# Layer 0: run sums of a block as one product of 128 rows, in place of per-tile products with same-destination matrices

**Trace summary.** The page is one execution under the profiler, slowest core; times in us unless marked ns, Lnnn a source line. Parts: engine busy times, 40 slices in busy tenths (PEclk is TensorE's granted clock), DMA queues, the critical chain, the costliest instruction groups (busy, mean ns, idle before and its releaser), DMA issues.

```text
span 4323.1 us, 86569 instructions
## 1 busy us (share of the span) xinstructions
PE 3360.8 (78%) x31445; PEld 2758.9 (64%) x31445; DVE 3221.4 (75%) x6328; ACT 2085.6 (48%) x6017; POOL 2168.8 (50%) x2554
## 2 busy tenths in 40 slices
PE   1399988879999925277745788858799999779995
PEld 1155555546555514277745687845799999769995
DVE  5488877757777744799957878767666666779997
ACT  2366655546666613499954567630322222144443
POOL 0377788858888740166722200000455555458883
PEclk7699999979999958588877899979899999989998
DMA  4677777778888720100002211123344444313332
GB/s 95 215 206 213 213 204 204 207 158 233 226 229 228 208 66 1 42 13 13 13 10 81 88 44 40 47 87 130 112 122 125 125 129 122 90 65 127 127 128 67
DMA packets 387384, 524.58 MB, mean 121 GB/s; under 512 B 85571, under 2 KB 315269, under 8 KB 386815
## 3 DMA queue, kind: packets, MB, share of 16 engines
q1 hardware_dynamic: 332799, 354.60, 27.7%
q0 software_dynamic: 54144, 164.25, 14.2%
HBM read 407.61 MB, written 111.07 MB: 120 GB/s over the span
## 4 chain that ended last, share of the span: by engine, by line
PE 36%; DVE 21%; POOL 21%; ACT 8%; issue 8%; DMA 3%; SPq 2%; DVEq 0%; POOLq 0%; ACTq 0%
POOL arena_a L1200 16%; PE psum L3721 5%; POOL arena_c L1238 4%; PE psum L3737 4%; PE psum L3672 4%; PE psum L3670 4%; PE psum L3037 4%; ACT arena_c L2981 3%; PE psum L3637 2%; PE psum L3696 2%; DVE arena_a L3217 2%; PE psum L3719 2%; PE psum L3309 2%; PE psum L3668 2%; DVE msg_parts L3459 1%
## 5 line engine op out<-in xcount | busy, mean ns | idle before, releaser
L1200 POOL DMA_INDIRECT arena_a<-src_table,src_tix x808 | 834.9, 1033 | 428.1 <-issue 386.2
L3441 POOL TENSOR_SCALAR node_hot<-arena_c 128x128 fp32r<-128x128 f32 x575 | 366.4, 649 | 905.0 <-DVE arena_c L3329 569.6
L3459 DVE SCALAR_TENSOR_TENSOR msg_parts<-psum,msg_parts 128x512 fp32r<-128x512 f32 (+2 forms) x644 | 425.1, 660 | 259.2 <-ACT msg_parts L3608 226.6
L3159 POOL TENSOR_SCALAR node_hot_dst<-arena_c 128x128 fp32r<-128x128 f32 x587 | 382.7, 669 | 123.4 <-DVE arena_c L3563 67.9
L3608 ACT ACTIVATE msg_parts<-psum 128x512 fp32r<-128x512 f32 (+2 forms) x325 | 186.4, 574 | 520.4 <-PE psum L3672 520.4
L3670 PE MATMUL psum<-arena_c,arena_a 128*128 128x128 bf16 x3675 | 406.4, 220 | 0.0
L3672 PE MATMUL psum<-arena_c,arena_a 128*128 128x128 bf16 x3675 | 406.4, 220 | 0.0
L3037 PE MATMUL psum<-arena_a,arena_c 128*128 128x150 f32 x1800 | 293.0, 333 | 102.9 <-ACT arena_c L2984 102.9
L3037 PEld LDWEIGHTS psum<-arena_a,arena_c 128*128 128x128 f32 x1800 | 287.4, 227 | 106.3 <-ACT arena_c L2984 106.3
L1394 ACT ACTIVATE arena_a<-arena_a 128x128 f32<-128x128 f32 x808 | 239.1, 297 | 198.6 <-DVE arena_a L1882 198.3
L3668 PE MATMUL psum<-src_tix,arena_a 128*128 128x128 bf16 x1225 | 272.4, 222 | 70.9 <-DVE arena_a L3345 37.2
(11 more groups left out here) (599 smaller groups left out, 10043.6 us busy)
## 6 DMA issues: line engine op xcount, KB each, us to landing
y_rows<-arena_c SPq DMA_DIRECT2D x101, 576.0 KB, 4.3
arena_a<-bucket_rows SPq DMA_DIRECT2D x150, 384.0 KB
arena_b<-near_keys SPq DMA_DIRECT2D x101, 252.0 KB
arena_a<-bucket_rows SPq DMA_DIRECT2D x50, 448.0 KB
arena_a<-bucket_lists SPq DMA_DIRECT2D x25, 896.0 KB
pair_counts<-arena_c SPq DMA_DIRECT2D x25, 800.0 KB
arena_a<-bucket_lists SPq DMA_DIRECT2D x25, 704.0 KB
arena_a<-src_table,src_tix POOLq DMA_INDIRECT x808
```

The source lines that it names most:

```text
L1200: e.indirect_dma_start(out_, None, table, bass.IndirectOffsetOnAxis(ap=idx, axis=0)).then_inc(sem, 16)
L3159: return e.tensor_scalar(node_hot3[at % RING_H][:, i, :], iota_row, dst_lo[:, b, t:t + 1], None, ALU.is_equal)
L3441: return e.tensor_scalar(node_hot[at % RING_M][:, i, :], iota_row, src_lo[:, b, 2 * k + j:2 * k + j + 1], None, ALU.is_equal)
L3459: e.scalar_tensor_tensor(out=to[:, 1, 0:nt, :], in0=bank[at % 4][:, 0:nt * P].rearrange("p (t f) -> p t f", f=P), scalar=0.0, in1=to[:, 0, ...
```

**Timings so far.**

| what | value |
|---|---|
| time, median of 3 runs | 4316.32 us (4314.59 to 4318.32) |
| profiled execution: its own time, its span | 4324.9 us, 4323.1 us |
| granted TensorE clock, mean | 0.886 |
| busy share of the span: PE, DVE, ACT, POOL | 78%, 75%, 48%, 50% |
| chain that ended last: largest line | POOL, the gathers of source rows (L1200), 16% |
| DMA: bytes, mean rate | 524.58 MB, 121 GB/s |
| stores to `y_rows` in layer 0 | 101 of 576.0 KB, 4.3 us from issue to landing |
| 1100 to 1300 us: PE, DVE, ACT, POOL busy | 186.5, 156.8, 132.4, 161.7 us |
| 1100 to 1300 us: DMA share, granted clock | 0.81, 1.00 |

**Task.**

```python
q_dst = Q[dst] + rel_q[edge_type].reshape(-1, H, DH)
k_src = K[src] + rel_k[edge_type].reshape(-1, H, DH)
v_src = V[src] + rel_v[edge_type].reshape(-1, H, DH)
...
euclid = jnp.sum(q_dst * k_src, axis=-1) / np.float32(np.sqrt(DH))
...
man_dist = jnp.linalg.norm(m[src] - m[dst], axis=-1)[:, None]
hyp = -hyp_beta[None, :] * man_dist * decay
logits = alpha * euclid + (1.0 - alpha) * hyp
seg_max = jax.ops.segment_max(logits, dst, num_segments=n)
ex = jnp.exp(logits - seg_max[dst])
denom = jax.ops.segment_sum(ex, dst, num_segments=n)
attn = ex / denom[dst]
agg = jax.ops.segment_sum(v_src * attn[..., None], dst, num_segments=n).reshape(n, D)
out = agg @ Wo + bo
```

**Change tried.** Destinations of a block span few nodes, so each run of a block gets one of 128 output rows: rows 0 to 111 for the destination modulo 112 (`RES`), for the edges of a run that crosses from one tile into the next a row of its tile (112 to 119), and rows 120 to 127 repeat the run that ends each tile. VectorE works the row numbers out once, ahead of the loop, in columns in SBUF (`row_col`, `last_col`, `first_col`), and in each block compares them with row numbers (`row_no_w`), all from SBUF. The eight products of a block are accumulated in one bank, ScalarE copies 128x144 out once, and two small stores go to `run_sums` and `last_sums`. The products that spread the destinations over the partitions, their loads and the stores of edge rows are gone from the loop. The maxima are sent through the same product, on the first edge of a run only.

```diff
@@ -52,6 +52,9 @@
 TIME_PARTS, WEIGHT_PARTS = (0, 0, 0, 1, 1, 2), (0, 1, 2, 0, 1, 0)
 NDEC = len(TIME_PARTS) + 3 * NET
 WIN = P - NET
+RES = P - 2 * TPB
+RES_ALL = RES + TPB
+ROUND = 8388608.0
...
@@ -994,9 +1012,17 @@
                         sp_l0_loads(e, j - 1, True)
                 if 0 <= n - 1 < NBLK:
                     sp_load_runs(e, n - 1, H, 0)
-                    sp_load_keys(e, n - 1, dst_hl, 0)
                 if n >= 3:
-                    sp_store_sums(e, 0, n - 3, 0)
+                    sp_store_runs(e, n - 3)
+            for s in range(2):
+                e.wait_ge(g.d_last[s], 16 * turns_a_layer(s, 2))
+            sp_last_rows(e, 0, 1, 1, last_sums)
+
+        def sp_store_runs(e, k):
+            s = k % 2
+            e.wait_ge(g.sums_out, 4 * (k + 1))
+            e.dma_start(run_sums[k * RES_ALL:(k + 1) * RES_ALL, :], sums_w[s][0:RES_ALL, :]).then_inc(g.d_y[s], 16)
+            e.dma_start(last_sums[k * TPB:(k + 1) * TPB, :], sums_w[s][RES_ALL:P, :]).then_inc(g.d_last[s], 16)
...
         def pool_l0_windows(e):
+            e.iota(row_no_w, [[1, P]], base=0, channel_multiplier=0, allow_small_or_imprecise_dtypes=True).then_inc(g.consts_ready, 1)
             positions = pool_positions(e, True)
             for n in range(NBLK + 3):
                 next(positions, None)
@@ -1229,6 +1261,7 @@
                         pool_gather(e, GS[n % RING][:, t, :], src0, src_tix[:, n * TPB + t:n * TPB + t + 1], g.d_gs[n % RING])
                 elif n - 2 < NBLK:
                     pool_w_distances(e, n - 2)
+            pool_end_rows(e, 0, 1, 1, run_sums, run_ix)
...
+        def pool_end_rows(e, L, phase, layers, table, ix):
+            YE = rows_of(L)[0]
             for s in range(2):
                 e.wait_ge(g.d_y[s], lane_base(s, 2, layers, 16))
             e.wait_ge(g.dve_through, phase)
             for b in range(NB):
-                pool_gather(e, YE[:, b, :], y_rows[L], end_ix[:, b:b + 1], g.d_nodeg)
+                pool_gather(e, YE[:, b, :], table, ix[:, b:b + 1], g.d_nodeg)
+
+        def pool_join(e, L, j, phase, layers):
+            CE = rows_of(L)[1]
+            if L:
+                pool_end_rows(e, L, phase, layers, y_rows[L], end_ix)
...
             e.wait_ge(g.pick_ready, k + 1)
             e.activation(pick_w[s][:, :, :], pick_w[s][:, :, :], ACT.Relu, bias=1.0, scale=-1.0).then_inc(g.pick_made, 1)
 
+        def act_run_sums(e, k):
+            s = k % 2
+            e.wait_ge(g.sums_pe, 4 * (k + 1))
+            if k >= 2:
+                e.wait_ge(g.d_y[s], 16 * (k // 2))
+                e.wait_ge(g.d_last[s], 16 * (k // 2))
+            e.activation(sums_w[s], bank[SUM_BANKS_W[s]][:, 0:WMAX], ACT.Copy).then_inc(g.sums_out, 4)
+
...
@@ -1435,8 +1482,6 @@
                     act_w_high(e, n + 1)
                 if b1:
                     act_w_squares(e, i1, 0)
-                if b3:
-                    act_sums(e, i3, D + H, 0, 0, y_stored(i3, 0), SUM_BANKS_W)
...
                     e.activation(tlog[s2][:, 2, :], tlog[s2][:, 0, :], ACT.Exp).then_inc(g.exp_rows, 1)
                 if b3:
-                    act_sums(e, i3, D + H, 1, 0, y_stored(i3, 0), SUM_BANKS_W)
+                    act_run_sums(e, i3)
                 if b1:
                     act_w_squares(e, i1, 1)
                 if b2:
                     e.wait_ge(g.max_cols, i2 + 1)
                     if i2 >= 2:
                         e.wait_ge(g.sums_pe, 4 * (i2 - 1))
-                        e.wait_ge(g.d_y[s2], 16 * (i2 // 2))
-                    e.activation(msg[s2][:, :, D:D + H], v3(bank[6][:, 2 * P:2 * P + R]), ACT.Copy).then_inc(g.exp_ready, 1)
-                    e.activation(ybuf[s2][:, :, D + H:D + 2 * H], v3(bank[6][:, P:P + R]), ACT.Copy).then_inc(g.max_copied, 1)
-                if b3:
-                    act_sums(e, i3, D + H, 2, 0, y_stored(i3, 0), SUM_BANKS_W)
-                if b3:
-                    act_sums(e, i3, D + H, 3, 0, y_stored(i3, 0), SUM_BANKS_W)
+                        e.wait_ge(g.gs_used, i2 - 1)
+                    e.activation(msg_w[s2][:, :, D:D + H], v3(bank[6][:, 2 * P:2 * P + R]), ACT.Copy).then_inc(g.exp_ready, 1)
+                    e.activation(max_w[s2], bank[6][:, P:P + R], ACT.Copy).then_inc(g.max_copied, 1)
...
+            own.step(e.tensor_scalar(all_near[:, 0:1], far, RES - 0.5, None, ALU.is_lt))
...
         def dve_l0_messages(e, k):
             s, r = k % 2, k % RING
             e.wait_ge(g.exp_ready, k + 1)
+            e.wait_ge(g.max_copied, k + 1)
             if k >= 2:
                 e.wait_ge(g.sums_pe, 4 * (k - 1))
-            e.tensor_tensor(msg[s][:, :, 0:D].rearrange("p t (h w) -> p t h w", h=H),
+            e.tensor_tensor(msg_w[s][:, :, D + H:D + 2 * H], v3(max_w[s]), bc(first_col[:, k * TPB:(k + 1) * TPB], 2, H), ALU.mult)
+            e.tensor_tensor(msg_w[s][:, :, 0:D].rearrange("p t (h w) -> p t h w", h=H),
                             GS[r][:, :, D:2 * D].rearrange("p t (h w) -> p t h w", h=H),
-                            bc(msg[s][:, :, D:D + H], 3, DH), ALU.mult).then_inc(g.gs_used, 1)
+                            bc(msg_w[s][:, :, D:D + H], 3, DH), ALU.mult).then_inc(g.gs_used, 1)
+
+        def dve_run_rows(e, k):
+            s = k % 2
+            if k >= 2:
+                e.wait_ge(g.sums_pe, 4 * (k - 1))
+            at = slice(k * TPB, (k + 1) * TPB)
+            e.tensor_tensor(same[s][:, :, 0:RES_ALL], bc(row_col[:, at], 2, RES_ALL), bc(row_no_w[:, 0:RES_ALL], 1, TPB), ALU.is_equal)
+            e.tensor_tensor(same[s][:, :, RES_ALL:P], bc(last_col[:, at], 2, TPB), bc(row_no_w[:, RES_ALL:P], 1, TPB), ALU.is_equal).then_inc(g.same_ready, 2)
+
+        def dve_run_columns(e, own):
+            dst_e = dst_col[:, 0:TT]
+            halves = ((0, HALF), (HALF, TT))
+            t0, t1, t2 = run_t
+            by_tile = lambda v: v.rearrange("p (k t) -> p k t", t=TPB)
+            own.step(e.tensor_scalar(t0, dst_e, 1.0 / RES, 0.5 / RES - 0.5, ALU.mult, ALU.add))
+            own.step(e.tensor_scalar(t0, t0, ROUND, None, ALU.add))
+            own.step(e.tensor_scalar(t0, t0, -ROUND, None, ALU.add))
+            own.mark(e.scalar_tensor_tensor(out=t0, in0=t0, scalar=-float(RES), in1=dst_e, op0=ALU.mult, op1=ALU.add))
+            own.step(e.tensor_scalar(t1, dst_e, float(N), -1000.0, ALU.is_ge, ALU.mult))
+            own.step(e.tensor_tensor(t0, t0, t1, ALU.add))
+            e.wait_ge(g.keys_read, 2 * NBLK)
+            e.wait_ge(g.consts_ready, 2)
+            tiles_8 = bc(row_no_w[:, RES:RES_ALL], 1, NBLK)
+            own.mark(e.memset(t1[:, 0:1], 0.0))
+            own.mark(e.tensor_tensor(t1[:, 1:HALF + 1], dst_e[:, 1:HALF + 1], bank[2][:, 0:HALF], ALU.is_equal))
+            own.mark(e.tensor_tensor(t1[:, HALF + 1:TT], dst_e[:, HALF + 1:TT], bank[6][:, 0:TT - HALF - 1], ALU.is_equal))
+            own.step(e.tensor_tensor(by_tile(t2), tiles_8, by_tile(t0), ALU.subtract))
+            own.step(e.tensor_tensor(t2, t2, t1, ALU.mult))
+            own.mark(e.tensor_tensor(row_col, t0, t2, ALU.add))
+            for i, (lo, hi) in enumerate(halves):
+                own.mark(e.scalar_tensor_tensor(out=first_col[:, lo:hi], in0=bank[1 + 6 * i][:, 0:hi - lo], scalar=no_edge, in1=dst_e[:, lo:hi],
+                                                op0=ALU.add, op1=ALU.not_equal))
+                own.mark(e.tensor_tensor(t1[:, lo:hi], dst_e[:, lo:hi], bank[2 + 4 * i][:, 0:hi - lo], ALU.is_equal))
+            own.settle()
+            own.step(e.scalar_tensor_tensor(out=by_tile(last_col), in0=tiles_8, scalar=float(TPB), in1=by_tile(t1), op0=ALU.add, op1=ALU.mult))
...
             e.memset(half_row, 0.5)
             e.memset(wd2_wide, 0.0)
+            e.memset(shift_w[:, 0:1], 0.0)
+            e.tensor_copy(shift_w[:, 1:P], ident[:, 0:P - 1])
+            e.tensor_scalar(final_w, ones[:, :], ident[:, P - 1:P], None, ALU.mult)
+            own.mark(e.tensor_scalar(no_edge, ident[:, 0:1], -5.0, None, ALU.mult))
             e.memset(wd1_2, 0.0).then_inc(g.l0_prep, 1)
+            dve_run_columns(e, own)
...
                     e.wait_ge(g.scanned, i2 + 1)
                     own.step(e.tensor_tensor(tl[:, 1, :], tl[:, 1, :], tl[:, 2, :], ALU.max))
                     e.tensor_tensor(tl[:, 0, :], tl[:, 0, :], tl[:, 1, :], ALU.subtract).then_inc(g.less_ready, 1)
-                    dve_same_half(e, i2, 0, dst_col, 0)
+                    dve_run_rows(e, i2)
                 if b1:
                     dve_w_scores(e, i1, 1)
-                if b2:
-                    dve_same_half(e, i2, 1, dst_col, 0)
-                if b1:
...
                     rows = e.matmul(picked[:, t, :], pick_w[s][:, 4 * hf + t, :], win_parts[s][:, part, :], start=(part == 0), stop=(part == 1))
             rows.then_inc(g.q_pe, 1)
 
+        def pe_run_sums(e, k):
+            s = k % 2
+            e.wait_ge(g.gs_used, k + 1)
+            e.wait_ge(g.same_ready, 2 * (k + 1))
+            if k >= 2:
```

(74 more changed lines are left out.)

**Effect.** Slower: a run takes 1.1% more time than it did.

The changed kernel takes 4365.76 us (median of 6 runs, 4362.97 to 4371.99), the one before 4317.03 us (6 runs): the ratio is 1.0114, 95% interval 1.0101 to 1.0127, so 49 us slower. The two profiled executions differ by less: 4359.94 us against 4324.9 us, spans of 4358.1 and 4323.1 us.

The account below looks back on a forecast made before the run. The prediction took GpSimd's gathers and square root to bound layer 0. Its terms, 30 + 6 + 4 - 5 - 5 = 30 us slower, gave 4346 us, range 4318 to 4370 us, with 0.70 on slower by over 0.2%.

Parts of the forecast that it names:

- GpSimd sets the pace: Layer 0: eight gathers and a square root, some 12.3 us a block; work taken from other engines or stores isn't on the path.
- a compare from SBUF alone lengthens a gather: Layer 0 blocks: compares reading SBUF alone add some 0.3 us of gathering per block, 101 x 0.3 = 30 us.
- the small product of the maxima costs 0.25 us: Early blocks: GpSimd waits for the message product, now behind a small product; about 25 x 0.25 = 6 us.
- the row numbers ahead of the loop: Before the loop: some 15 operations, an estimated 14 us of VectorE, counted as 4 us since GpSimd can run ahead.
- the end of the loop: Loop's end: fewer products and a small store in place of one of 4.3 us, -5 us.
- the pause near 900 us: Near 900 us a scattered DMA waits among the stores; this pause may get shorter, -5 us.
- both terms on the gathers: Layer 0: 30 us for gathers beside the SBUF compares, and 6 us for early blocks' wait for the message product.

**Why the prediction was right, and which terms were mis-sized.**

The main cause: the change made VectorE's compare of a block, 128x960 and 1.14 us, read both of its operands from SBUF, where the compares before had read one from PSUM. GpSimd, whose eight gathers and one square root set the pace of layer 0, starts a gather during that compare, and this gather took 1.46 us in place of 0.96 us in a late block. In the first 24 blocks less of the compare is left when the gather starts (mostly 0.45 us against 0.63 us), and it takes 1.25 us on average. With the row numbers moved to PSUM and nothing else changed, the kernel took 4327.9 us in place of 4365.8 us, with the compare exactly as long. That is 38 us; against the kernel before, which took 4317.0 us beside the one and 4322.9 us beside the other, it is 44 us.

- That GpSimd sets the pace, and that work taken from TensorE, ScalarE and the stores gains nothing: right for the late blocks. There TensorE's busy time for a block fell from 11.4 to 11.0 us, ScalarE's from 8.1 to 7.0 us and the DMA share from 0.81 to 0.63, and a block went from 12.23 to 12.80 us all the same. With the row numbers in PSUM and the small product of the maxima left out, a late block takes 12.23 us again, no less. VectorE waits 2.79 us of each block for GpSimd's square root, so its own added work isn't the reason either; with a further compare of 0.94 us that reads PSUM the kernel took 4353.4 us, less than without it.
- That a compare from SBUF alone lengthens a gather, by 0.3 us a block and 30 us in all: the mechanism was right, and its size is the term that was furthest off. The extra was read off as the difference between two gathers (1.23 us beside a product with both inputs in SBUF, 0.96 us beside a compare with one in PSUM), as if a held-up gather always cost that. It measured 0.50 us in a late block, and taking it away gave 38 to 44 us. What counts is how much of the VectorE operation is left when the gather starts: 0.42 us of the message product before, 0.63 us of the new compare.
- That the small product of the maxima costs 0.25 us in some 25 early blocks, 6 us: right for those blocks (between the two traces with and without it, the first 24 differ by 5.8 us), but as a term for the whole mis-sized in the same direction, because the later blocks were put at nothing. It moves the big message product 0.12 us later against the gathers in every block, so the gather beside that went from 1.23 to 1.38 us. With this product left out as well (and zeros in place of the maxima) the kernel took 4315.1 us, 12.7 us less.
- That the row numbers ahead of the loop cost 4 us: open. Their operations fill VectorE from 173.9 to 186.3 us. The first square root comes at 206.3 us before and at 204.9 us after, but at 208.6 to 210.2 us in the four kernels run later, which have these operations and a copy of the row numbers to PSUM.
- That the end of the loop gives 5 us back: not shown. From the last square root to the start of the last gather behind the loop it is 83.7 us before, and 79.5, 80.3, 83.4, 84.3 and 84.6 us in the five kernels with the new end. That the pause near 900 us gives 5 us: open. Its two longest blocks take 55.5 us before and 46.7 to 50.5 us in those five, but the kernel before has one trace only.

The parts, each against the kernel before as it ran beside it: 44 us for the compares, 13 us for the small product, and some -8 us for the rest of the change with its lighter traffic (without the other two the kernel took 4315.1 us against 4322.9 us, ratio 0.9988, 0.9978 to 0.9998) make the 49 us. The -8 us doesn't come from the late blocks; in single traces the first 24 blocks are 6.5 us and the four around the pause 7.3 us shorter than before, and which work taken away does it is open. The time of 4365.8 us lay inside the stated range of 4318 to 4370 us by 4 us and 20 us above the 4346 us named: both terms on the gathers were too small, 36 us where 57 us were measured, and the width of the range took that in.

A page of the Trainium skill bears on the cause: "SBUF — State Buffer", section "Who interferes with whom", says that a VectorE instruction with two SBUF inputs contends with a GpSimd instruction that reads SBUF, and that one with at most one SBUF input, outside the two-port modes, doesn't. The runs agree: 1.46 us for the gather beside the compare with two SBUF inputs, 0.94 us beside the same compare with one, and 0.95 us beside a reduction of 128x1024 with one SBUF input and none in PSUM. That it is the gather's reading of its indices which waits would fit, and no run here shows it.

**What to carry to other kernels.**

When GpSimd issues the gathers that set the pace, look at every VectorE operation beside it for operands that lie both in SBUF: leaving one of them in PSUM, even a constant that is copied there once, cost VectorE nothing here (1.14 us either way) and was worth 38 to 44 us. Price such an operation not by its own length but by what is left of it when the next gather starts, and expect that any small operation put ahead of it shifts that. Work and bytes taken from engines that wait (here 1.1 us of ScalarE and 0.4 us of TensorE in each late block, and 53 MB of traffic) bought nothing in the late blocks and some 8 us in all.

**What the runs showed of the hardware that had not been expected.**

How long a gather is held follows closely from the overlap. Times are from the timelines above, and the extra is over the 0.95 us of a free gather:

| kernel, operation with both inputs in SBUF | left of it when the gather starts | gather | extra |
|---|---|---|---|
| before, message product | 0.42 us | 1.23 us | 0.28 us |
| before, product of 128x256 | 0.25 us | 1.07 us | 0.12 us |
| after, message product | 0.55 us | 1.38 us | 0.43 us |
| after, compare | 0.63 us | 1.46 us | 0.51 us |
| second compare added, both from SBUF | 1.51 us | 2.33 us | 1.38 us |
| second compare added from PSUM, the next gather | 0.24 us | 1.07 us | 0.12 us |
| row numbers in PSUM, compare (one input in SBUF) | 0.64 us | 0.94 us | none |

In all rows but the last, the extra is what was left less 0.12 to 0.14 us. It isn't peculiar to these blocks: in the changed kernel's trace, 97 gathers that start during the compare take from 0.98 to 1.74 us, and each ends 0.82 to 0.84 us after the compare does. Two big operations in a row hold a gather without a gap; the compare of 128x64 behind the big one, also from SBUF alone, adds nothing, and why it doesn't is open.

What a gather needs, it seems to get right at its start. One begun 0.36 us ahead of the compare took 0.96 us, and that compare took its usual 1.15 us. Where both start together, GpSimd can win, as in this place of the kernel with the row numbers in PSUM:

```profile
1071.26 0.46 DVE L1982 TENSOR_TENSOR win_parts<-arena_b,win_parts 128x256 fp32r<-128x256 f32 x1
...
1071.27 0.94 POOL L1231 DMA_INDIRECT arena_a<-src_table,src_tix  x1 [0.30 <-issue]
```

The gather isn't held, and the product, which has both inputs in SBUF, takes 0.46 us in place of its 0.41 us. So the 0.13 us aren't a delay before the gather needs anything; that the VectorE operation lets go about that long before its recorded end would fit, and isn't shown. Here the runs differ from what the Trainium skill's page "SBUF — State Buffer", section "SBUF: two separate sides", says: that whichever starts first has the shared pair of ports for its whole instruction and the other fully blocks. VectorE does hold the gather until it is all but over, but a gather of 0.95 us held the product by 0.05 us here, and a compare that began 0.36 us after a gather not at all; the measurement decides.

More work on VectorE even made the kernel faster: the added compare from PSUM moved the compare from SBUF behind the start of a gather, and the time fell from 4365.8 to 4353.4 us.
